# V token by token ahead of the passes, kept in DRAM and read back in each pass, in place of V^T and transposes

### Which function is being tuned?

```python
def reference(x, wq, wk, wv, wo, W_gate, b_gate, W_e, b_e):
    # x (2, 512, 512) f32; 32 query heads, 8 key/value heads of 128; window 64; 8 experts, top 2
    xn = layernorm(x)
    q, k, v = xn @ wq.T, xn @ wk.T, xn @ wv.T      # split into heads; 4 query heads a key/value head
    s = q @ k.T / sqrt(128), where (j <= i) & (i - j < 64), else -inf
    attn = (softmax(s) @ v) @ wo.T
    logits = xn @ W_gate + b_gate
    y_all = relu(xn @ W_e + b_e)                   # of every expert
    y = mean of y_all over the two experts with the highest logits
    return x + attn + y
```

### What was edited?

The wv weights of all eight groups are loaded first, in four chunks of two groups, into the halves of w_e and w_o, which are free until the first pass. V is computed for all tokens and groups ahead of the passes, with the tokens as rows: 16 products of 12 matmuls ("values"), one for each tile of tokens and half of the groups. Its two halves are stored to a DRAM tensor v_rows (8 MB in all). In each pass v of the next group is read back, once plain and once shifted by 64 tokens, in six DMAs for each batch. The items V^T and "t", the tile vT and the shifting DMAs are gone; ten items a pass remain of fourteen, and they are placed anew. Layer normalisation is made in groups of 2, 2 and 4 tiles in place of 4 and 4, and the constants that GpSimd makes come partly later.

```diff
-ITEM = [("k", 0), ("v", 0), ("t", 0), ("q", 0), ("q", 1), ("q", 2), ("q", 3)]
+ITEM = [("k", 0), ("q", 0), ("q", 1), ("q", 2), ("q", 3)]
-ITEMS = {0: [(1, 2), (1, 3)], 1: [(1, 4), (1, 5)], 3: [(1, 6)],
-         5: [(2, 0), (2, 1)], 6: [(2, 2), (2, 3)], 7: [(2, 4)], 8: [(2, 5), (2, 6)], 9: [(3, 0), (3, 1)]}
+ITEMS = {0: [(1, 0), (1, 1)], 1: [(1, 2), (1, 3)], 3: [(1, 4)],
+         5: [(2, 0)], 6: [(2, 1)], 8: [(2, 2), (2, 3)], 9: [(2, 4)]}
-CHUNKS = ["e0a", "e0b", "o0", "o1", "e1a", "e1b", "kv", "q0", "q1", "e2a", "e2b"]
-FIRST = ["kv", "q0", "q1"]
+CHUNKS = ["e0a", "e0b", "o0", "o1", "e1a", "e1b", "k", "q0", "q1", "e2a", "e2b"]
+FIRST = ["k", "q0", "q1"]
+PRE = ["v0", "v1", "v2", "v3"] + FIRST
+LN_GROUPS = [(0, 2), (2, 4), (4, 8)]
+NV = 2 * T
+VS = 4
+    v_rows = nc.dram_tensor("v_rows", (2, ROWS, G * HD), fp32, kind="Internal").ap()
-        vT = sb("vT", [P, NTOK])
+        w_v = w_e, w_o
+        v_new = [h[:, 1, :, :, :].rearrange("p j h q -> p (j h q)").rearrange("p (s n) -> p s n", s=VS) for h in qT]
# SyncE
+            def v_store(n):
+                t, h = divmod(n, 2)
+                sp.wait_ge(v_out, n + 1)
+                for part in range(2):
+                    sp.dma_start(v_rows[part, t * P:(t + 1) * P, h * 512:(h + 1) * 512],
+                                 F(v_new[part])[:, n % VS, :]).then_inc(v_kept[n % VS], 16)
+            def v_load(g, b):
+                rows = v_rows[:, b * NTOK:(b + 1) * NTOK, bass.ds(g * HD, HD)].rearrange("h (c p) d -> p h c d", p=P)
+                dst = F(v_both)[:, b, :, :, :, :]
+                for h in range(2):
+                    sp.dma_start(dst[:, h, :, 1, :], rows[:, h, :, :]).then_inc(v_in[b], 16)
+                    sp.dma_start(dst[W:P, h, :, 0, :], rows[0:W, h, :, :]).then_inc(v_in[b], 16)
+                    sp.dma_start(dst[0:W, h, 1:TB, 0, :], rows[W:P, h, 0:TB - 1, :]).then_inc(v_in[b], 16)
+            for t, c in ((0, None), (1, 0), (None, 1), (2, None), (3, 2), (None, 3), (4, None), (5, None), (6, None), (7, None)):
+                if t is not None:
+                    x_load(t)
+                if c is not None:
+                    v_weights(c)
...
+            for b in range(NB):
+                for s in range(VS):
+                    sp.wait_ge(v_kept[s], 32 * (NV // VS) * (b + 1) // NB)
+                v_load(0, b)
             sp.wait_ge(routed, 1)
             def a_pass(g, last):
...
-                    if name == "e1a":
-                        shift_v(g, 1)
                 if not last:
-                    shift_v(g, 2)
+                    for b in range(NB):
+                        sp.wait_ge(o_mm, unit(g, (b + 1) * TB))
+                        v_load(g + 1, b)
# ScalarE
+            def v_hi_half(n):
+                act.wait_ge(v_mm, n + 1)
+                if n >= VS:
+                    act.wait_ge(v_kept[n % VS], 32 * (n // VS))
+                nc.scalar.copy(v_new[0][:, n % VS, :], p_item[n % 2][:, :]).then_inc(v_hi, 1)
# VectorE
-                if kind == "v":
-                    dve.wait_ge(item_mm, nth(g, half, i) + 1)
-                    nc.vector.tensor_copy(vT[:, :], src[:, :]).then_inc(item_out, 1)
-                    return
+            def v_lo_half(n):
+                dve.wait_ge(v_hi, n + 1)
+                nc.vector.tensor_tensor(v_new[1][:, n % VS, :], p_item[n % 2][:, :], F(v_new[0])[:, n % VS, :],
+                                        ALU.subtract).then_inc(v_out, 1)
# TensorE
-                if kind == "t":
-                    for c in range(TB):
-                        ins = nc.tensor.transpose(dst[:, c * P:(c + 1) * P], vT[:, c * P:(c + 1) * P], ident[:, :])
+            def values(n):
+                t, h = divmod(n, 2)
+                pe.wait_ge(ln_lo, t + 1)
+                if t == 0:
+                    pe.wait_ge(w_split, pre_count(f"v{2 * h + 1}"))
+                if n >= 2:
+                    pe.wait_ge(v_out, n - 1)
+                product(p_item[n % 2][:, :], [(cut(xT, A, k, slice(t * P, (t + 1) * P)), cut(w_v[h], A, k, A))
+                                              for k in range(KC)]).then_inc(v_mm, 1)
-            item(0, 0, 0)
-            item(0, 0, 1)
-            x_transposed(4)
-            x_transposed(5)
-            item(0, 0, 2)
-            item(0, 0, 3)
-            x_transposed(6)
-            x_transposed(7)
+            for t in range(2, T, 2):
+                values(t - 2)
+                values(t - 1)
+                x_transposed(t)
+                x_transposed(t + 1)
+            values(6)
+            values(7)
...
                         if t == 0:
-                            pe.wait_ge(v_shifted, 48 * (2 * g + b + 1))
+                            pe.wait_ge(v_in[b], 96 * (g + 1))
```

More of the change, by code:

```diff
@@ L40 @@
 EPS = 1e-5
-ITEM = [("k", 0), ("v", 0), ("t", 0), ("q", 0), ("q", 1), ("q", 2), ("q", 3)]
+ITEM = [("k", 0), ("q", 0), ("q", 1), ("q", 2), ("q", 3)]
 NI = len(ITEM)
-HI_COUNT = [sum(k != "v" for k, _ in ITEM[:i + 1]) for i in range(NI)]
-NH = HI_COUNT[-1]
 STEPS = T + 2
-ITEMS = {0: [(1, 2), (1, 3)], 1: [(1, 4), (1, 5)], 3: [(1, 6)],
-         5: [(2, 0), (2, 1)], 6: [(2, 2), (2, 3)], 7: [(2, 4)], 8: [(2, 5), (2, 6)], 9: [(3, 0), (3, 1)]}
+ITEMS = {0: [(1, 0), (1, 1)], 1: [(1, 2), (1, 3)], 3: [(1, 4)],
+         5: [(2, 0)], 6: [(2, 1)], 8: [(2, 2), (2, 3)], 9: [(2, 4)]}
 ITEM_AHEAD = (0, 1)
@@ L58 @@
 XG_BUF = [0, 1, 0]
-CHUNKS = ["e0a", "e0b", "o0", "o1", "e1a", "e1b", "kv", "q0", "q1", "e2a", "e2b"]
-SLOT = {"e0a": 0, "e0b": 1, "o0": 2, "o1": 3, "e1a": 0, "e1b": 1, "kv": 2, "q0": 3, "q1": 0, "e2a": 1, "e2b": 2}
-FIRST = ["kv", "q0", "q1"]
-NC, NF = len(CHUNKS), len(FIRST)
+CHUNKS = ["e0a", "e0b", "o0", "o1", "e1a", "e1b", "k", "q0", "q1", "e2a", "e2b"]
+FIRST = ["k", "q0", "q1"]
+PRE = ["v0", "v1", "v2", "v3"] + FIRST
+SLOT = {"e0a": 0, "e0b": 1, "o0": 2, "o1": 3, "e1a": 0, "e1b": 1, "k": 2, "q0": 3, "q1": 0, "e2a": 1, "e2b": 2,
+        "v0": 0, "v1": 1, "v2": 2, "v3": 3}
+NC, NF = len(CHUNKS), len(PRE)
+LN_GROUPS = [(0, 2), (2, 4), (4, 8)]
+NV = 2 * T
+VS = 4
 SUM_FIRST = [6, 7]
@@ L81, in split_count, with pre_count, pre_arrived @@
     return NF + g * NC + chunks_of(last).index(name) + 1
+def pre_count(name):
+    return PRE.index(name) + 1
+def pre_arrived(name):
+    return 16 * sum(SLOT[c] == SLOT[name] for c in PRE[:pre_count(name)])
 def arrived(g, name, last=False):
     slot = SLOT[name]
-    ahead = sum(SLOT[c] == slot for c in FIRST)
+    ahead = sum(SLOT[c] == slot for c in PRE)
     a_pass = sum(SLOT[c] == slot for c in CHUNKS)
@@ L118, in build @@
         xT = pair("xT", [P, KC, ROWS])
-        w_kv = pair("w_kv", [P, 2, KC, P])
+        w_k = pair("w_k", [P, KC, P])
         w_q = pair("w_q", [P, HG, KC, P])
@@ L217, in build @@
         tiles_done, lanes_done, table_mm, table_done = sem("tiles_done"), sem("lanes_done"), sem("table_mm"), sem("table_done")
-        v_shifted = sem("v_shifted")
+        v_mm, v_hi, v_out = sem("v_mm"), sem("v_hi"), sem("v_out")
+        v_kept = [sem(f"v_kept{i}") for i in range(VS)]
+        v_in = [sem("v_in0"), sem("v_in1")]
         item_mm, item_hi, item_out = sem("item_mm"), sem("item_hi"), sem("item_out")
@@ L233, in F, with staged, v_slice @@
             return a.bitcast(fp32)
+        def staged(name):
+            if name == "k":
+                return stage[:, SLOT[name], 0:KC * HD]
+            if name[0] == "v":
+                return stage[:, SLOT[name], :].rearrange("p (g k d) -> p g k d", g=2, k=KC)
+            return stage[:, SLOT[name], :]
+        def v_slice(w, c):
+            at = (c % 2) * 2 * HD
+            return w[:, :, at:at + 2 * HD].rearrange("p k (g d) -> p g k d", g=2)
         def nth(g, half, i):
@@ L252, in _, with slot_of @@
         def _(sp):
-            att = {"kv": lambda g: wkv[g, :, :], "q0": lambda g: wq[g, :, 0:1024], "q1": lambda g: wq[g, :, 1024:2048],
+            att = {"k": lambda g: wkv[g, :, 0:KC * HD],
+                   "q0": lambda g: wq[g, :, 0:1024], "q1": lambda g: wq[g, :, 1024:2048],
                    "o0": lambda g: wo[g, :, 0:1024], "o1": lambda g: wo[g, :, 1024:2048]}
-            for t in range(T):
+            def slot_of(name):
+                return stage[:, SLOT[name], 0:KC * HD] if name == "k" else stage[:, SLOT[name], :]
@@ L256, in _, with x_load, v_weights @@
+            def x_load(t):
                 sp.dma_start(acc[:, t, :], x[t * P:(t + 1) * P, :]).then_inc(x_in[t], 16)
-                if t == TB - 1:
-                    sp.dma_start(stage[:, SLOT["kv"], :], att["kv"](0)).then_inc(w_in[SLOT["kv"]], 16)
+            def v_weights(c):
+                src = wkv[2 * c:2 * c + 2, :, KC * HD:2 * KC * HD].rearrange("g p n -> p g n")
+                sp.dma_start(stage[:, SLOT[f"v{c}"], :].rearrange("p (g n) -> p g n", g=2), src
+                             ).then_inc(w_in[SLOT[f"v{c}"]], 16)
@@ new lines, in pre_load, with xn_store @@
+            def pre_load(name, free):
+                sp.wait_ge(w_split, free)
```

(252 more changed lines are left out.)

4 lines of the change are left out of this document (1 added, 3 removed).

### What does the profiler show before the change?

One profiled execution on the slowest core, in us unless ns is written; L12 is line 12 of the kernel. 1 busy time (PEld: TensorE's weight loads), 2 busy tenths in 40 slices (PEclk: granted clock), 3 DMA queues, 4 the chain that ended last, 5 costly groups with the idle time before them and its releaser, 6 DMA issues.

```text
span 709.0 us, 11234 instructions
## 1 busy us (share of the span) xinstructions
PE 682.9 (96%) x3650; PEld 576.0 (81%) x3650; DVE 499.6 (70%) x777; ACT 347.7 (49%) x888; POOL 309.3 (44%) x275
## 2 busy tenths in 40 slices
PE   7998999999999999999999999999999999999996
PEld 6776788888888788887888878888888878888785
DVE  7678786388855788468873878638885587836885
ACT  3235653457425663265532665435743467335552
POOL 6235662238422581245702566123742248224415
PEclk9999999999999999999999999999999999999999
DMA  8635615136162452544434452424617145253134
GB/s 281 221 117 134 181 43 171 33 86 206 27 191 43 110 145 63 150 85 117 105 92 112 85 163 58 149 54 85 204 18 199 39 96 162 56 162 80 37 75 178
DMA packets 42015, 81.75 MB, mean 115 GB/s; under 512 B 4496, under 2 KB 18832, under 8 KB 42000
## 3 DMA queue, kind: packets, MB, share of 16 engines
q1 hardware_dynamic: 36224, 67.14, 32.3%
q0 software_dynamic: 5776, 14.42, 9.9%
HBM read 61.36 MB, written 12.85 MB: 105 GB/s over the span
## 4 chain that ended last, share of the span: by engine, by line
PE 67%; DVE 17%; ACT 9%; issue 5%; DMA 1%; DVEq 0%; ACTq 0%; SPq 0%
PE p_item L858 29%; PE p_out L1024 12%; PE p_y L858 6%; ACT ring L568 6%; PE p_out L1028 6%; PE p_o L858 4%; DVE ring L827 4%; PE p_pt L996 3%; PE p_scores L984 3%; DVE ring L801 2%; DVE nmax L806 2%; ACT w_o_hi L481 2%; DVE ring L798 2%; DVE qT_lo L627 2%; DVE oT_lo L773 1%
## 5 line engine op out<-in xcount | busy, mean ns | idle before, releaser
L381 POOL TENSOR_TENSOR w_e_lo<-stage,w_e_hi 128x1024 fp32r<-128x1024 f32 x46 | 117.9, 2770 | 87.5 <-ACT w_e_hi L481 87.5
L568 ACT ACTIVATE ring<-ring,nmax 128x128 f32<-128x128 f32 x256 | 99.8, 392 | 88.0 <-DVE nmax L806 88.0
L387 POOL TENSOR_TENSOR carry<-iota_e 128x1 f32<-128x1 f32 x69 | 24.5, 355 | 213.7 <-ACT y L588 209.0
L827 DVE TENSOR_TENSOR ring<-ring,rinv 128x512 f32<-128x512 f32 x64 | 112.1, 1751 | 2.2
L858 PE MATMUL p_item<-xT_hi,w_q_hi 128*128 128x512 f32 x256 | 104.0, 406 | 0.0
L1024 PE MATMUL p_out<-w_o_hi,oT_hi 128*128 128x512 f32 x256 | 102.3, 400 | 0.8 <-ACT oT_hi L581 0.8
L858 PE MATMUL p_item<-xT_hi,w_q_lo 128*128 128x512 f32 x256 | 100.3, 392 | 0.0
L1024 PE MATMUL p_out<-w_o_lo,oT_hi 128*128 128x512 f32 x256 | 100.0, 391 | 0.0
L858 PE MATMUL p_item<-xT_lo,w_q_hi 128*128 128x512 f32 x256 | 99.8, 390 | 0.0
L627 DVE TENSOR_TENSOR qT_lo<-p_item,qT_hi 128x512 fp32r<-128x512 f32 x64 | 43.2, 684 | 51.8 <-ACT qT_hi L493 51.8
L581 ACT CAST oT_hi<-p_o 128x512 fp32r<-128x512 f32 x64 | 37.5, 586 | 81.0 <-PE p_o L858 81.0
(11 more groups left out here) (161 smaller groups left out, 1554.6 us busy)
## 6 DMA issues: line engine op xcount, KB each, us to landing
stage<-in_we SPq DMA_DIRECT2D x46, 512.0 KB, 4.9
stage<-in_wq SPq DMA_DIRECT2D x16, 512.0 KB, 5.2
stage<-in_wo SPq DMA_DIRECT2D x16, 512.0 KB, 5.2
be_b<-in_be SPq DMA_DIRECT2D x23, 256.0 KB, 3.6
stage<-in_wkv SPq DMA_DIRECT2D x8, 512.0 KB, 4.7
v<-v SPq DMA_DIRECT2D x16, 256.0 KB, 5.3
v<-v SPq DMA_DIRECT2D x32, 96.0 KB, 5.4
y_rows<-y POOLq DMA_DIRECT2D x3, 768.0 KB, 6.2
```

Of the source, the lines that this page charges most:

```text
L381: nc.gpsimd.tensor_tensor(lo_ap, stage[:, SLOT[name], :], F(hi_ap), ALU.subtract).then_inc(w_split, 1)
L568: e = nc.scalar.activation(pr[:, s % 2, c, :], pr[:, s % 2, c, :], ACT.Exp, bias=nmax[:, s % 2, c:c + 1], scale=1.0, accum_out=rsum[:, s % ...
L827: nc.vector.tensor_tensor(pr[:, s % 2, :, :], pr[:, s % 2, :, :], over(rinv[:, :], 4, P), ALU.mult).then_inc(p_norm, 1)
```

### How long did it take before?

| what | value |
|---|---|
| median of 3 runs | 713.16 us |
| span of the profiled execution | 709.0 us |
| TensorE busy, whole span | 682.9 us (96%) |
| VectorE busy | 499.6 us (70%) |
| ScalarE busy | 347.7 us (49%) |
| GpSimd busy | 309.3 us (44%) |
| TensorE busy, 0 to 30 us | 24.1 us |
| TensorE busy, 300 to 400 us | 98.6 us |
| granted TensorE clock | 1.00 in every stretch |
| first scores of the first pass | 49.1 us |
| bytes moved by DMA | 81.75 MB, 115 GB/s |

### What happened to the run time?

The edit cost 4.6% of the run time.

The changed kernel takes 746.1 us against 712.8 us (medians): the ratio is 1.046, 95% interval 1.043 to 1.049. It is 33 us slower. In the profiled executions the spans are 741.4 and 709.0 us, 32.4 us apart.

The account below looks back on a forecast made before the run. TensorE was taken to bound the kernel; 713.2 less 6.6 (transposes), 1.4 (idle time) and 1 (softmax waits), plus 5 (reload at seven boundaries), gave 709 us, range 700 to 722.

Parts of the forecast that it names:

- the thirteen products added ahead of the passes: V products moved to the prologue, 2.7 us each: first scores go from 49 to about 83 us, each pass sheds 5.4 us.
- no gain by itself: Moving the V products ahead of the first pass was claimed to leave the total time unchanged.
- Busy 98.6 of 100 us: TensorE inside the passes, at full clock: the time was claimed to follow its instruction stream and few waits.
- The strongest case against the forecast: Pass boundaries: reload slower or delaying wo's halves, each costing 2.5 us or more, 722 us; chance of slower 0.29.
- 0.7 us a boundary or 5 us: Charge at seven pass boundaries for the reload of v ahead of the expert weights in SyncE's order.
- The 6.6 us of transposes: Sixteen sets of four transposes on TensorE, 0.41 us each set, claimed to disappear.
- The 1 us for easier waits on the softmax: Sixteen VectorE copies of 0.68 us go, easing a 12.4 us wait on the softmax's VectorE work by perhaps 1 us.
- The 1.4 us of idle time ahead of two transposes: Idle time before the transposes of tiles 4 and 5, claimed to mostly vanish behind V products.
- The second product: Second V product in the prologue: claimed to wait for four weight chunks, until about 17 us.
- full clock: TensorE's clock inside the passes, taken as full; no term for a lower clock stood in the sum.

### Why was the prediction wrong?

It forecast 709 us, a small gain, and the kernel took 746 us, outside the range of 700 to 722.

**Main cause.** In each of seven passes TensorE stands idle 2.7 us at step 6, 18.6 us in all, and the clock fell with it in four of them. It waits for VectorE's multiply of the probabilities, which takes 4.8 us there in place of 0.7, while GpSimd makes the low halves of expert weights. The kernel before had the same slow multiply, and it ended 0.06 us before TensorE needed it, since step 5 held two products; the change moved one of them, V^T, ahead of the passes, where it costs its full 2.7 us. With GpSimd's work beside the multiply cut to 64 of 1024 elements the changed kernel took 717.8 us, 28 us less; with the ten items moved so that two stood in step 5 again, 724.5 us, 22 us less. In the kernel before, the same cut of GpSimd's work did next to nothing (711.8 against 712.9 us).

**The step that failed.** The prediction said that the thirteen products added ahead of the passes would come off them at full price, 5.4 us a pass, "no gain by itself". It priced TensorE work by its spacing wherever it stood. Ahead of the passes that holds: 14 more products before the first scores (the prediction had 13; a K product of the first pass now stands there too) are 38 us, and the scores came 41.5 us later (90.6 against 49.1 us). In a pass it does not. 84.5 us less 5.4 us and two sets of transposes (0.8 us) would be 78.3 us; the pass took 82.3 us, and 83.8 to 84.2 us where the clock fell. The 4 us between are the waits: 2.65 us at step 6, 0.89 at step 8, where step 7 had lost its only item, and 0.4 or more at step 1. From the first scores to the end the kernel took 651 us against 660: 9 us less, for 41.5 us more ahead, and that is the 32 us between the spans. With 11 of 12 matmuls of each V product taken out of the passes of the kernel before, and nothing added, a pass took 82.1 us too, and the kernel 699.6 us: only 13 us came back of the 32 that its timeline shows gone. "Busy 98.6 of 100 us" said that the passes were full, not that what filled them was needed for the length: in step 5 it stood beside a chain of ScalarE's exponentials and VectorE's slow multiply that was as long. The listing of groups gave the multiply a mean of 1.75 us, and that mean hid times from 0.69 to 4.92 us; the timeline had them.

**The other side.** The strongest case against the forecast named the reload at a pass boundary. That mechanism is there as told: ScalarE waits for expert weights, then makes the exponentials of step 0, and TensorE waits at step 1. The size given, 0.7 us a boundary or 5 us, was near: 0.4 to 0.75 us of waits each, and without the reload the kernel took 738.8 us, 7 us less. It was the wrong suspect for the other 26.

**The gains.** The 6.6 us of transposes did leave. The 1 us for easier waits on the softmax had the wrong sign: 12.4 us of them became 38.8, though VectorE had less to do. The 1.4 us of idle time ahead of two transposes went, but 5.7 and 2.7 us came in its place earlier, for the first normalised tile and for the last chunks of V weights. The tile was late because ScalarE first waited for a chunk of V weights and converted it, until 8.4 us, and only then took the square root that the normalisation needs. The second product started at 24.1 us, not at 17.

**The clock.** Not in the sum at all. With idle times of 2.6 to 2.7 us the granted clock fell to 1.2 GHz in four of seven passes, each some 1.6 us longer for it, and it was there from 12 to 19 us in the prologue too. What the waits and the transposes leave of the 32.4 us between the spans is 9 us; that it is all the clock's was not shown. The prediction took "full clock" from a kernel in which no wait from the second pass to the seventh was above 0.93 us.

**The multiply.** That VectorE and GpSimd hold each other up is what the Trainium skill states, in "SBUF — State Buffer", section "SBUF: two separate sides": they share a port pair under an exclusive lock, and a VectorE operation with two SBUF inputs is blocked by a GpSimd one that reads SBUF and started first. The trace agrees: the multiply reads ring and rinv from SBUF and stretched to 4.83 us, while a subtract that reads PSUM took its usual 0.69 us at 300.83 us, under the same GpSimd work. The page says for the whole instruction; here it lasted for both GpSimd instructions, from 301.64 us to 306.47 us, when GpSimd had been done at 305.91 us. That the lock is how it comes about was not tested apart from the cut.

**What stays open.** With GpSimd's work cut, the changed kernel still took 5 us more than the kernel before (717.8 against 712.9). In its profiled execution the first scores came 44.0 us later, of which 14 products are 38 us, and the rest of the kernel took 37.2 us less. So some 6 us are lost ahead of the passes, to waits and to the low clock, and 0.89 us a pass at step 8; no run took these apart.

### What carries over to other kernels?

Work moved out of a loop saves only what it did not hide: before moving it, find in the timeline the chain on other engines that runs beside each piece, and subtract. When the filler shrinks, put what is left where that chain is longest; two products run earlier were worth 22 us here. And look at the spread of a group, not its mean: an operation that is seven times slower in one place marks where the filler must stay.

### What did the hardware show beyond that?

- A 128x512 VectorE multiply with two SBUF inputs took 0.69 us alone and 4.83 to 4.94 us beside two GpSimd operations of 2.6 us each; with these cut to 64 elements, 0.74 to 0.78 us.
- Idle gaps of 2.6 to 2.7 us on TensorE came with the lower clock in four cases of seven, and not in the other three, with gaps of the same length; a matmul of 512 columns was then spaced 0.43 us in place of 0.23. Gaps of 1.95 to 2.02 us did the same, in four cases of seven, in the kernel before with its V products emptied.
